# Attention pooling on 8 cores: the totals of the last four rows summed by VectorE from their exponentials

**Profile.** The page is one execution under the profiler, slowest core; times in us unless marked ns, Lnnn a source line. Parts: engine busy times, 40 slices in busy tenths (PEclk is TensorE's granted clock), DMA queues, the critical chain, the costliest instruction groups (busy, mean ns, idle before and its releaser), DMA issues.

```text
span 50.4 us, 1496 instructions; the slowest of 8 cores (49.9 to 50.4 us)
## 1 busy us (share of the span) xinstructions
PE 45.0 (89%) x550; PEld 33.1 (66%) x550; DVE 31.0 (61%) x166; ACT 26.6 (53%) x78; POOL 27.5 (54%) x36
## 2 busy tenths in 40 slices
PE   2999619999999999999999999999999999999600
PEld 1335316859875996976679699566988657578300
DVE  3007909999994362967946099497436927975230
ACT  0381000399990499695019969800896903827200
POOL 5209809999439829999991899993069200000000
PEclk9999999999999999999999999999999999999999
DMA  0499799999999999999976888761000000000000
GB/s 0 81 283 132 167 313 293 288 312 319 282 388 355 310 338 345 294 382 315 302 189 183 235 204 224 214 159 54 0 0 0 0 0 0 13 0 8 12 5 2
DMA packets 2770, 8.83 MB, mean 175 GB/s; under 512 B 419, under 2 KB 1452, under 8 KB 2508
## 3 DMA queue, kind: packets, MB, share of 16 engines
q1 hardware_dynamic: 2474, 8.50, 57.3%
q10 hardware_dynamic: 290, 0.24, 2.1%
HBM read 8.71 MB, written 0.03 MB: 173 GB/s over the span
## 4 chain that ended last, share of the span: by engine, by line
PE 78%; DMA 12%; SPq 2%; DVE 1%; issue 1%
PE h_bank L488 41%; DMA x<-x_in 12%; PE s_bank L530 12%; PE s_bank L540 11%; PE w_banks L562 3%; PE w_banks L488 3%; SPq L218 2%; PE h_bank L593 2%; PE h_bank L575 2%; PE s_bank L593 1%; PE w_banks L593 1%; DVE y_turned L418 1%; PE w_banks L511 1%; DVE inv_turned L412 0%; DVE turned L407 0%
## 5 line engine op out<-in xcount | busy, mean ns | idle before, releaser
L488 PE MATMUL h_bank<-x,w_eff 128*128 128x200 f32 x120 | 23.1, 341 | 1.6 <-DMA x<-x_in 1.5
L488 PEld LDWEIGHTS h_bank<-x,w_eff 128*128 128x128 f32 x120 | 19.9, 190 | 4.2 <-issue 2.1
L295 ACT ACTIVATE relu<-h_bank,bias 128x200 f32<-128x200 f32 x60 | 20.4, 435 | 1.5 <-PE h_bank L488 1.4
L399 DVE CUSTOM_DVE_ANT_0 product<-w_banks,x 128x200 f32<-128x200 f32 x48 | 13.9, 355 | 0.0
L245 POOL TENSOR_TENSOR w_eff<-first 128x512 f32<-128x512 f32 x10 | 10.4, 1041 | 5.8 <-DVE parts L380 3.7
L249 POOL TENSOR_TENSOR w_eff<-w_eff,first 128x512 f32<-128x512 f32 x10 | 12.7, 1273 | 0.8
L353 DVE SCALAR_TENSOR_TENSOR w_eff<-first,w_banks 128x128 f32<-128x128 f32 x24 | 6.6, 337 | 2.7 <-ACT w_banks L326 2.7
L530 PE MATMUL s_bank<-x,x_weights 128*12 128x200 f32 x128 | 6.6, 334 | 0.0
L540 PE MATMUL s_bank<-relu,relu_weights 128*12 128x200 f32 x128 | 6.4, 333 | 0.0
L308 ACT ACTIVATE exps<-neg_score,neg_max 128x200 f32<-128x200 f32 x3 | 1.4, 463 | 7.7 <-DVE neg_max L369 7.7
L540 PEld LDWEIGHTS s_bank<-relu,relu_weights 128*12 128x12 f32 x128 | 3.6, 93 | 1.6
(11 more groups left out here) (49 smaller groups left out, 28.5 us busy)
## 6 DMA issues: line engine op xcount, KB each, us to landing
x<-x_in SPq DMA_DIRECT2D x2, 1600.0 KB, 17.4
x_tok<-x_tok_in SPq DMA_DIRECT2D x2, 884.0 KB
x<-x_in SPq DMA_DIRECT2D x4, 400.0 KB, 8.2
x<-x_in SPq DMA_DIRECT2D x1, 800.0 KB, 10.5
x<-x_in SPq DMA_DIRECT2D x3, 200.0 KB, 6.2
x<-x_in SPq DMA_DIRECT2D x2, 100.0 KB, 2.7
first<-first_in ACTq DMA_DIRECT2D x1, 160.0 KB, 2.9
mask<-mask_in SPq DMA_DIRECT2D x1, 100.0 KB, 8.0
```

Source lines behind the costliest of these rows:

```text
L295: done = nc.scalar.activation(relu[:, row, :], hidden_of(row), ACT.Relu, bias=bias[:, row:row + 1])
L399: done = nc.vector.tensor_tensor_reduce(product[:, r * QUAD + g, :], places[:, r, g, 0:TOKENS], x[:, row, :], scale=1.0, scalar=0.0, op0=A ...
L488: done = nc.tensor.matmul(hidden_of(row), w_eff[:, row, :], x[:, row, :], start=True, stop=True)
```

**Old kernel.**

- time, median of 3: 52.54 us (52.28 to 52.71)
- the profiled execution: 52.56 us, span 50.4 us
- spans of the 8 cores: 49.9 to 50.4 us
- mean granted clock, dies 0 and 1: 0.992, 1.000
- busy, share of the span: PE 89%, PEld 66%, DVE 61%, ACT 53%, POOL 54%
- the chain that ended last: PE 78%, DMA 12%, SP queue 2%, DVE 1%

**Task.**

```python
# transformer_out (512, 200, 128), candidate (512, 128), mask (512, 200), all float32 but the mask
cand_exp = broadcast(candidate[:, None, :])                 # (B, T, D)
att_input = concatenate([transformer_out, cand_exp, transformer_out * cand_exp], axis=-1)
h = att_input @ W1 + b1                                     # (B, T, 128)
h = where(h >= 0, h, a * h)
scores = (h @ W2 + b2)[..., 0]                              # (B, T)
scores = where(mask, scores, -inf)
weights = softmax(scores, axis=-1)
return einsum('bt,btd->bd', weights, transformer_out)       # (B, D)
```

**Change tried.** Group 4 is one quad, with place 3 in its block: its exponentials lie on partitions 3, 35, 67 and 99. VectorE now sums `exps` along the tokens on every partition and inverts the sums; it scales the products by them. The scaling waits for both the reciprocal and the products. The stored partitions are 3, 35, 67 and 99 in place of 0, 32, 64 and 96. The products still have 129 columns.

```diff
+        last_total, last_inv = sb("last_total", [P, 1]), sb("last_inv", [P, 1])
...
+        last_summed = sem("last_summed")
...
                 sp.wait_ge(rows_scaled[k], GROUP_QUADS[k])
-                sp.dma_start(out_turned[:, slots, :], y_turned[0:P:QUADRANT, slots, :]).then_inc(turned_stored, 16)
+                first = place_of(k, 0) if k == GROUPS - 1 else 0
+                sp.dma_start(out_turned[:, slots, :], y_turned[first:P:QUADRANT, slots, :]).then_inc(turned_stored, 16)
...
-            def scale_rows(k, quads):
-                for r in quads:
-                    slot = slots_of(k).start + r
-                    dve.wait_ge(inv_ready, slot + 1)
-                    nc.vector.tensor_scalar(y_turned[:, slot, :], summed_ps(k, r)[:, 0:D],
-                                            inv_turned[:, slot:slot + 1], None, ALU.mult).then_inc(rows_scaled[k], 1)
+            def invert_last():
+                dve.wait_ge(exp_ready, GROUPS)
+                nc.vector.tensor_reduce(last_total[:, :], exps[:, (GROUPS - 1) % 2, 0:TOKENS], axis=mybir.AxisListType.X,
+                                        op=ALU.add).then_inc(last_summed, 1)
+                dve.wait_ge(last_summed, 1)
+                nc.vector.reciprocal(last_inv[:, :], last_total[:, :]).then_inc(last_summed, 1)
+
+            def scale_last():
+                dve.wait_ge(last_summed, 2)
+                dve.wait_ge(rows_summed, SLOTS)
+                nc.vector.tensor_scalar(y_turned[:, SLOTS - 1, :], summed_ps(GROUPS - 1, 0)[:, 0:D], last_inv[:, :],
+                                        None, ALU.mult).then_inc(rows_scaled[GROUPS - 1], 1)
...
             copy_turned(4)
-            invert(4, 0)
-            scale_rows(4, range(GROUP_QUADS[4]))
+            invert_last()
+            scale_last()
```

**Outcome.** Run time went down by 0.85%.

| | before | changed |
|---|---|---|
| time, median of 9 each | 52.44 us (52.26 to 53.86) | 51.96 us (51.69 to 52.19) |
| ratio, 95% interval | | 0.9915 (0.9886 to 0.9945) |
| the profiled execution: time, slowest span | 52.56, 50.4 us | 51.94, 50.2 us |
| the same, time less span | 2.16 us | 1.74 us |
| instructions in all, busy ones of VectorE | 1496, 166 | 1498, 167 |

What follows compares the result with a forecast made beforehand. The prediction took the kernel's end to be bound by the last four rows' unoverlapped chain through TensorE, VectorE and the store. Removing 0.17 us reciprocal and 0.03 us hand-over gave 52.54 - 0.20 = 52.34 us, range 52.05 to 52.65.

Steps and rivals of the forecast that it cites:

- the reciprocal leaves the path: End of kernel, VectorE: the 0.17 us reciprocal at 47.82 and the 0.03 us hand-over behind it leave the last chain.
- the scaling starts 0.20 us sooner: Last VectorE step: the scaling could start at 47.82 in place of 48.02, 0.20 us sooner.
- the sum and its reciprocal are hidden beside the products: VectorE behind the last copy: the new pair ends at 47.64 or 47.72, before the products end at 47.79.
- a sum of twice the length could eat the gain: Counter-case on VectorE: a 0.72 us sum ends its reciprocal at about 48.00; with a little more, time is 52.65 us.
- nothing else stands between it and the end: Behind the last store, issued at 48.4: it moves earlier by the scaling's 0.20 us, and the whole time with it.
- The start, 52.54 us: Whole kernel: the time before the change, from which the prediction subtracted 0.20 us.
- 0.4% is about the size of the spread of the runs before: Whole time: the predicted 0.4% gain is about as large as the spread of earlier runs, 52.28 to 52.71 us.

**Why the prediction had the direction and missed the size.**

Predicted were 52.34 us within 52.05 to 52.65, and 0.20 us or 0.4% of gain. Measured were 51.96 us and a ratio of 0.9915, 0.85%. The main cause of the measured outcome is outside the span of the profile: time less the slowest core's span fell by 0.34 us, from 2.13 to 1.79 us, and it fell because VectorE's program got two instructions longer (181 for 179 in the traces), not because of what they do. Only 0.13 us comes from the shorter chain at the end. So the direction came out right for the stated reason in its smaller part only; the larger part the prediction didn't have.

- That the reciprocal leaves the path: right. In the changed kernel's chain no reciprocal stands between the products and the scaling.
- That the scaling starts 0.20 us sooner: this term was mis-sized. From the end of the products to the scaling it was 0.23 us before and is 0.10 us after, so 0.13 us. The prediction let the scaling start where the reciprocal had started, 0.03 us behind the products. But the scaling now waits for two semaphores, and the second wait is an instruction of its own: 0.03 + 0.02 + 0.05 us.
- That the sum and its reciprocal are hidden beside the products, by only 0.07 to 0.15 us: hidden they are, by 0.28 us. The sum took 0.35 us, close to the 0.36 us of the nearest row; it started 0.09 us before the end of the copy's record, where the prediction had it wait for that end and 0.03 us more.
- That a sum of twice the length could eat the gain: it didn't occur.
- That behind the store "nothing else stands between it and the end", so that the whole time falls by what the path loses, 52.54 - 0.20: this is the step that failed. It holds for the span: with two more reciprocals on the path, 0.40 us, the slowest span rose from 50.3 to 50.7 us. It doesn't hold for the time, which rose by only 0.14 us in that kernel, as VectorE had three more instructions there and time less span was 1.87 us. The prediction took the 2.16 us between time and span as fixed and never asked what sets them.
- The start, 52.54 us, was the median of three executions; nine gave 52.44. From there the gain on the path alone gives 52.44 - 0.13 = 52.31 us, well inside the range; the 0.34 us outside the span make it 51.97, and 51.96 was measured.
- That 0.4% is about the size of the spread of the runs before: 52.28 to 52.71 is 0.43 us or 0.8%, twice the 0.20 us.

What shows that the 0.34 us go with VectorE's instruction count: with the reciprocal put back on the path and the sum kept, the path was 0.07 us longer than before the change and the kernel still faster, ratio 0.9959 (0.9930 to 0.9988), time less span 1.89 us. With the tiles, the semaphore and the stored partitions of the change alone it was 2.13 us. Two memsets of an unread tile behind VectorE's last work brought it to 1.83 us (its executions were all disturbed, so this one stands on the difference and not on the time), the same two on GpSimd left it at 2.13 us (ratio 1.0009). And the changed kernel with two of VectorE's memsets moved to GpSimd was back at 2.11 us and kept only the gain of the path: ratio 0.9971 (0.9932 to 1.0010), where 0.13 us is 0.9975. That part is too small for its interval to tell it from nothing; the chain shows it.

What stays open is how the count works. Two more instructions gave 1.79 to 1.83 us, three more 1.87 to 1.89 us; other counts weren't tried, so it isn't known whether it is a step, a period or a matter of where the program's parts come to lie. Nor did any run show whether the 0.34 us lie ahead of the span or behind it. The Trainium skill (Runtime: NRT & Kernel Launch, The ~15µs preamble/postamble breakdown) places barriers and the reset of semaphores ahead of and behind the kernel; no run here shows which of them, if any, is in the 2.13 us, and one more semaphore left that figure as it was. Its section Instruction fetch mechanics on the same page says that an engine fetches its program in blocks of 16 KiB while it executes, and that crossing into the next is mostly hidden; no run here shows such a block in the 0.34 us.

**What to carry to other kernels.**

Subtract the slowest core's span (first to last instruction) from the time in every run, and compare that difference between two kernels before explaining a small change by its path: here it moved by 0.34 us, more than the path did. A control with the same number of instructions on each engine (two idle memsets added, or two moved to another engine) splits the two parts in one run. And when a wait on a second engine is added in front of the last instruction, count it: here it took back 0.07 of 0.20 us.

**What the hardware showed that was not expected.**

- Time less span is a steady figure for each program (29 executions of the kernel before: 2.06 to 2.18 us), also in executions with a disturbed span (2.09 to 2.13 us in three with spans of 51.9 to 52.2 us), and it went with VectorE's instruction count: 2.11 to 2.13 us with the count of the kernel before, 1.79 to 1.89 us with two or three more.
- A wait on a second semaphore ahead of a VectorE instruction cost 0.07 us on the path (0.10 us from the products' end to the scaling, where the reciprocal with one wait had started 0.03 us behind it).
- The sum began 0.09 us before the end of the copy ahead of it on the same engine (46.83, the copy's record running from 46.75 for 0.17 us), while a reciprocal that waits for the sum began 0.04 us behind its end (47.22, behind 46.83 + 0.35).
